# Weight work of the scan spread over other steps, the gate group computed with tokens on partitions, and the first quad's maxima reduced in pairs and written by engines

## The chip, the cores and the metric

The kernel runs on the 8 cores of one Trainium2 chip. Each core computes half of the rows (256 of 512 tokens) of one of four sequences; the cores exchange nothing. A core has five engines: TensorE (PE, with its weight loads as PEld), VectorE (DVE), ScalarE (ACT), GpSimd (POOL) and SyncE (SP), which here only starts DMAs. The metric is the time of one execution in device microseconds on the slowest core.

## The reference, cut to what matters

Two layers, each a gated cross layer and a gated feed-forward:

```python
x = x + tanh(g_xattn[0]) * ssm(ctx, layernorm(x), ...)              # selective scan, 16 states
x = x + tanh(g_ffn[0]) * ffn(layernorm(x), w_gate, w_up, w_down)
x = x + tanh(g_xattn[1]) * attention(layernorm(x), ctx, pos, pos, ...)   # 32 heads of 16, softmax
x = x + tanh(g_ffn[1]) * linear(layernorm(x), weight)
# ffn: activations quantised to 8 bits a token, weights to three values
gate = act_quant(x) @ weight_quant(w_gate).T ;  up = act_quant(x) @ weight_quant(w_up).T
out  = act_quant(fwht(silu(gate) * up)) @ weight_quant(w_down).T
```

`act_quant` scales each token by its largest absolute value; `weight_quant` divides by the mean absolute value, rounds and clips to -1, 0, 1; `fwht` is a Walsh-Hadamard transform over 2048 values.

## The kernel before, in words

The program is written by hand for each engine, in the order in which the engine runs it, with semaphores between them. It has these stages, one after the other (times of the profiled execution): projections and the set-up of the scan (to 44 us), the scan (to about 141), the first feed-forward with its gate stage (152.8 to 182), its `down` product, the queries (to 220.7), attention (to 292), and the last linear layer.

**Scan.** There are 16 blocks (`n`, one per state) of four steps (`e`), 64 steps `k` in all. In each block POOL multiplies the input (`drive`, L1496) and the states (`weigh_states`, L1504), two operations each; ACT makes two decay rows a step (L869, L881); DVE runs one scan a step (L1209), a weighing (L1159) and two small copies; PE turns, dots and sums. POOL's `drive(n + 1)` waits for the scans of block n - 1, its `weigh_states` for those of the block that it weighs. Beside this the weights of the feed-forward are made ternary in chunks: ACT sums absolute values (L802) and rounds (L807), DVE cuts a rounded chunk to bf16 (`cut_chunk`, L1186, 128x2048) and floors two chunks (`floor_piece`, L1192, 128x4096). Two tables say behind which step k an engine does which of it:

```python
spread_work(act_work, "round", GATE, (12, 14, 16, 18))
spread_work(dve_work, "cut", GATE, (14, 17, 19, 22))
spread_work(dve_work, "floor", GATE, (18, 25))
```

SP loads a piece of `down` when two gate chunks are cut, into the space they leave, and then, in the same queue, the last rows of the states.

**Gate stage.** Eight groups (four for each of two token tiles), each 512 hidden values of 128 tokens, hidden values on partitions. PE runs 16 products of 128x128 for gate and 16 for up (`hidden_group`, L591). The token's scale is a row there, so POOL (`sbc`), PE and ACT (`srep`, L948) first copy it to all partitions; DVE multiplies (`scale_gate`, L1272), ACT applies Silu (L956), DVE multiplies with up (`times_up`, L1278). Steps of the Hadamard transform follow on POOL (`fly_begin`) and DVE (`fly_second`, `fly_third`, `fly_group`, up to L1309) behind the groups, and PE does the rest of it in `hadamard` (L614), one for each token tile. 18 warming products (`keep_warm`, L402) stand ahead of the first.

**Attention.** Heads come in eight quads, each quad has four units (128 keys each), 32 units in all. For the softmax a score matrix is first computed only for its maxima: 64 products (`max_scores`, L688), each reduced by DVE (L1383). A quad's maxima are turned by PE (`move_maxima`, L697), split into a high and a low part by ACT (L999) and DVE (L1391) and written by two DMAs on POOL's queue (L1560) into two more rows of the queries, rows 96 and 97 of `qT`; the product that the exponential reads (L742) subtracts them so. Sixteen scores run ahead of the first unit; then each unit has two. Scores use banks 0 and 1 in turn: a score waits until the one before the last is reduced. In a unit PE runs a score, the weighing of the values two units back (`weigh`, L708), two products L742, a score, two more products; ACT then does one exponential of 128x1024 (L1014).

## Time and profile before

| | us |
|---|---|
| median of 3 runs (lowest to highest) | 310.21 (309.19 to 311.23) |
| the profiled execution | 309.0 |
| its span on the slowest core | 307.2 |
| busy: PE / DVE / ACT / POOL | 250.0 / 245.9 / 191.4 / 133.3 |
| granted TensorE clock, cores | 0.922 to 0.938 |

The busy times are sums over stages with different limits: what a change in one stage is worth is read from that stage, by what is waited for last there. Times in the rows count from the first instruction. A granted clock of 1.00 is 2.4 GHz and 0.50 is 1.2 GHz.

### The profile page before, as it was taken

What the parts mean: (1) busy time and instruction counts of PE and PEld (TensorE: products, weight loads), DVE (VectorE), ACT (ScalarE), POOL (GpSimd) and SP (SyncE); (2) the same over time, 40 slices, a digit from 0 to 9 for tenths busy, and PEclk for the clock granted to TensorE, in tenths of its full rate; (3) what the DMA queues carried; (4) which work ended last, traced back from release to release, by engine and by line L of the source; (5) the groups of instructions that cost most, each with busy time, mean ns of one, the idle gap of its engine ahead of it and who ended that gap; (6) DMA issues with size and microseconds to landing.
All of it is one profiled execution on the core that took longest, in us unless ns stands there. A gap on an engine that the chain in (4) does not pass through costs nothing.

```text
span 307.2 us, 4631 instructions; the slowest of 8 cores (303.6 to 307.2 us)
## 1 busy us (share of the span) xinstructions
PE 250.0 (81%) x1635; PEld 136.8 (45%) x1641; DVE 245.9 (80%) x424; ACT 191.4 (62%) x299; POOL 133.3 (43%) x134
## 2 busy tenths in 40 slices
PE   8986555865596848889799778887879999999994
PEld 3331543534343425544498566434313444455541
DVE  3496977999999997999897998645697888866574
ACT  2547888999879999997831103724503676776221
POOL 0016545997779999983139630010411111120010
PEclk9999675995789996999999999999975999999999
DMA  5993999507999612000635303774122200000001
GB/s 144 234 357 97 248 216 269 198 0 214 188 278 272 144 50 89 1 1 2 196 64 94 51 1 51 154 148 137 43 50 52 52 16 3 2 4 16 3 0 68
DMA packets 14123, 32.31 MB, mean 105 GB/s; under 512 B 2994, under 2 KB 3986, under 8 KB 13074
## 3 DMA queue, kind: packets, MB, share of 16 engines
q1 hardware_dynamic: 13380, 31.86, 40.9%
q8 instruction: 13, 0.21, 0.3%
q0 software_dynamic: 576, 0.10, 0.2%
q14 instruction: 10, 0.08, 0.1%
q10 hardware_dynamic: 144, 0.06, 0.1%
HBM read 26.57 MB, written 0.56 MB: 88 GB/s over the span
## 4 chain that ended last, share of the span: by engine, by line
PE 39%; DVE 24%; ACT 11%; POOL 11%; issue 7%; DMA 7%; SPq 1%; POOLq 0%; DVEq 0%
PE ps L708 6%; PE ps L742 6%; DMA work<-in_gate 5%; PE ps L688 5%; POOL rows_values L1504 4%; POOL work L1496 4%; PE ps L505 3%; DVE work L1383 2%; ACT ps L881 2%; ACT work L869 2%; PE ps L614 2%; PE ps L635 2%; ACT gate L802 2%; PE ps L402 2%; PE ps L720 2%
## 5 line engine op out<-in xcount | busy, mean ns | idle before, releaser
L1383 DVE TENSOR_REDUCE work<-ps 128x1 f32<-128x512 f32 x64 | 41.6, 686 | 10.5 <-PE ps L688 10.3
L1209 DVE TENSOR_TENSOR_SCAN shared<-ps,rows_values,work 128x256 f32<-128x256 f32 x64 | 46.0, 737 | 0.7 <-ACT ps L881 0.3
L1014 ACT ACTIVATE work<-ps 128x1024 f32<-128x1024 f32 x32 | 32.7, 1023 | 21.1 <-PE ps L742 20.7
L1504 POOL TENSOR_TENSOR rows_values<-shared,down 128x512 f32<-128x512 f32 x30 | 41.7, 1406 | 6.5 <-DVE shared L1209 6.5
L1496 POOL TENSOR_TENSOR work<-work,down 128x512 f32<-128x512 f32 x32 | 42.1, 1339 | 3.2 <-DVE work L1132 3.2
L485 PE MATMUL ps<-work,rows_t 128*32 128x128 f32 x256 | 12.5, 323 | 28.3 <-DVE work L1159 28.3
L505 PE MATMUL ps<-rows_values,ident_ones 128*128 128x512 f32 x64 | 33.1, 641 | 0.0
L881 ACT ACTIVATE ps<-work,packed 128x256 f32<-128x256 f32 x64 | 29.0, 462 | 5.5 <-DVE shared L1209 3.9
L869 ACT ACTIVATE work<-work,packed 128x256 f32<-128x256 f32 x64 | 31.1, 498 | 1.6 <-DVE work L1129 1.6
L688 PE MATMUL ps<-work 96*128 96x512 bf16 x64 | 26.7, 420 | 3.1 <-DVE work L1383 3.0
L1560 POOL DMA_DIRECT2D work<-work x16 | 8.1, 508 | 46.4 <-ACT work L999 41.2
L807 ACT ACTIVATE work<-work,packed,wrec 128x2048 f32<-128x2048 f32 x13 | 26.9, 2084 | 0.0
L402 PE MATMUL ps<-gate 128*128 128x512 bf16 x102 | 25.3, 402 | 1.4 <-DVE gate L1042 1.2
L485 PEld LDWEIGHTS ps<-work,rows_t 128*32 128x32 f32 x256 | 7.2, 124 | 40.4 <-DVE work L1159 37.3
L742 PE MATMUL ps<-work 98*128 98x256 bf16 x128 | 24.7, 286 | 0.0
L463 PE MATMUL ps<-ident_ones,work 128*128 128x128 f32 x128 | 22.7, 331 | 1.7 <-DVE rows_t L1142 1.7
L1457 POOL TENSOR_SCALAR small<-small 128x1 f32<-128x1 f32 (+1 forms) x7 | 1.6, 226 | 47.2 <-DVE small L1070 47.1
L708 PE MATMUL ps<-work,rows_values 128*32 128x256 f32 x256 | 20.9, 399 | 0.1
L463 PEld LDWEIGHTS ps<-ident_ones,work 128*128 128x128 f32 x128 | 17.8, 169 | 5.4 <-issue 3.5
L1159 DVE TENSOR_TENSOR work<-ps,work 128x1024 f32<-128x1024 f32 x16 | 19.3, 1206 | 0.1
L742 PEld LDWEIGHTS ps<-work 98*128 98x128 bf16 x128 | 10.5, 101 | 17.3 <-issue 12.4
L614 PE MATMUL ps<-shared,work 128*128 128x256 f32 x64 | 14.3, 382 | 3.7 <-DVE work L1309 3.7
(192 smaller groups left out, 488.3 us busy)
## 6 DMA issues: line engine op xcount, KB each, us to landing
work<-in_gate SPq DMA_DIRECT2D x2, 2048.0 KB, 16.0
down<-rows_hbm SPq DMA_DIRECT2D x8, 512.0 KB, 9.4
work<-in_up SPq DMA_DIRECT2D x2, 2048.0 KB, 18.4
work<-in_down SPq DMA_DIRECT2D x2, 2048.0 KB, 16.6
work<-work SPq DMA_DIRECT2D x48, 64.0 KB, 2.4
work<-work SPq DMA_DIRECT2D x46, 32.0 KB, 2.0
work<-in_ctx_kv SPq DMA_DIRECT2D x2, 512.0 KB, 5.6
work<-in_x_all SPq DMA_DIRECT2D x1, 1024.0 KB, 12.1
```

What stands on the lines that cost most here:

```text
L463: last = tr(ps[:, MOVED_BANK + t, e * P:(e + 1) * P], reach[:, n % 2, e, t * P:(t + 1) * P], ident)
L505: mm(ps[:, e // 2, :], ident, pair, start=n == 0, stop=n == DS - 1).then_inc(ysum, 1)
L688: mm(ps[:, n_max % 2, :], qT[0:KROWS, h, t * P:(t + 1) * P], kT[0:KROWS, h, :], start=True, stop=True).then_inc(st_max, 1)
L708: last = mm(ps[row:row + 32, 6, 0:SQ], vx[:, kt, at:at + 32], pt[:, unit % 4, j, :], start=kt == 0, stop=kt == UNITS - 1)
L742: last = mm(ps[:, slot + j // 2, (j % 2) * SQ:(j % 2 + 1) * SQ], kT[0:KROWS + 2, QUAD * q + j, v * P:(v + 1) * P], qT[0:KROWS + 2, QUAD * ...
L869: f(reach[:, n % 2, e, :], to_end[:, e, :], ACT.Exp, scale=a_neg[:, e, n:n + 1]).then_inc(reached, 1)
L881: f(decay(k), delta[:, 1, e, :], ACT.Exp, scale=a_neg[:, e, n:n + 1]).then_inc(da_ready, 1)
L1014: f(pt[:, unit % 4].rearrange("p j c -> p (j c)"), ps[:, 2 + 2 * (unit % 2):4 + 2 * (unit % 2), :].rearrange("p a c -> p (a c)"), ACT.Exp, ...
L1209: v.tensor_tensor_scan(hs[:, n % 2, e, :], decay(k), dbu[:, n % 2, e, :], starts[:, n % 2, e:e + 1], ALU.mult, ALU.add).then_inc(scan_done, 1)
L1383: v.tensor_reduce(mx[:, t, h:h + 1], ps[:, n_max % 2, :], AX.X, ALU.max).then_inc(max_done, 1)
L1496: g.tensor_tensor(dbu[:, n % 2, e:e + 2], du[:, 1, e:e + 2], spread(rows_of(n, 0)), ALU.mult).then_inc(dbu_done, 1)
L1504: g.tensor_tensor(prod[:, n % 2, e:e + 2], hs[:, n % 2, e:e + 2], spread(rows_of(n, 1)), ALU.mult).then_inc(prod_done, 1)
```

## The change

It has three parts. In the scan, the table for DVE moves: the four cuts and two floors of the gate weights go from steps 14 to 25 to steps 18 to 50, and the up weights shift by a few steps. In the gate stage, tokens are on partitions: the quantised tokens are the stationary operand and four products of 128x512 make a group, the token's scale becomes the per-partition scale of ACT's Silu, PE turns the result back by four f32 transposes and ACT copies them out; the replicated scale, `scale_gate` and the 18 warming products are gone. In attention, the first quad's eight scores are reduced in four pairs, their maxima go by eight products straight onto partitions 96 to 127 (each maximum broadcast to 32 columns), and ACT and DVE write rows 96 and 97 themselves, with no DMA; the row of ones under the low part becomes -1 for that quad. Ten scores in place of sixteen run ahead of the first unit, and units 0 to 5 have three. The second quad's turn moves from behind unit 0 to behind unit 1.

```diff
-GATE_BANKS = (0, 1, 6, 7)
+GATE_BANKS, TURNED_BANKS = (0, 1), (6, 7)
...
-PREFILL, FIRST_MOVE = 16, 9
+PAIRED, EXTRA_UNITS = QUAD, 6
...
-        spread_work(dve_work, "cut", GATE, (14, 17, 19, 22))
-        spread_work(dve_work, "floor", GATE, (18, 25))
-        spread_work(dve_work, "cut", UP, (38, 41))
-        spread_work(dve_work, "floor", UP, (43,))
+        spread_work(dve_work, "cut", GATE, (18, 22, 26, 30))
+        spread_work(dve_work, "floor", GATE, (34, 50))
+        spread_work(dve_work, "cut", UP, (38, 42))
+        spread_work(dve_work, "floor", UP, (46,))
...
+            def gate_group(i):
+
+                t, g = i // GROUPS, i % GROUPS
...
-                    pe.wait_ge(srep_ready, 1)
+                else:
+                    pe.wait_ge(silu_done, i - 1)
+                for k in range(4):
+                    blocks = gate16[:, k, :].rearrange("p (o c) -> p o c", c=P)[:, FOURS[g]::GROUPS, :]
+                    last = mm(ps[:, GATE_BANKS[i % 2], :], xqT[:, k, t * P:(t + 1) * P], blocks, start=k == 0, stop=k == 3)
+                last.then_inc(gate_ps, 1)
+
+            def up_group(i):
                 if i == 0:
                     pe.wait_ge(w_floored, 4)
                 if i >= 4:
                     pe.wait_ge(inter_done, i - 3)
                 hidden_group(2 + i % 4, up16, i).then_inc(up_ps, 1)
+
...
+                pe.wait_ge(silu_done, i + 1)
+                if i >= 2:
+                    pe.wait_ge(gate_turned, i - 1)
+                for a in range(GROUPS):
+                    last = tr(ps[:, TURNED_BANKS[i % 2], a * P:(a + 1) * P], sg[:, i % 2, a, :], ident)
+                last.then_inc(gate_moved, 1)
+
+            gate_group(0)
+            for i in range(OP):
+                if i + 1 < OP:
+                    gate_group(i + 1)
+                up_group(i)
+                turn_gate(i)
...
-            pe.wait_ge(gate_scaled, GROUPS + 1)
-            keep_warm(0, 18)
...
+            def paired_scores(h):
+
+                if h >= 3:
+                    pe.wait_ge(max_done, TQ * (h - 2))
+                for t in range(TQ):
+                    max_score(2 * (h % 3) + t)
...
+            def move_first_maxima():
+
+                pe.wait_ge(max_done, QUAD * TQ)
+                for h in range(QUAD):
+                    for t in range(TQ):
+                        last = mm(ps[KROWS:KROWS + 32, 6 + h // 2, (h % 2) * SQ + t * P:(h % 2) * SQ + (t + 1) * P],
+                                  mx[:, t, h:h + 1].broadcast_to([P, 32]), ident, start=True, stop=True)
+                last.then_inc(maxT_ps, 1)
...
-            max_scores(FIRST_MOVE)
-            move_maxima(0)
-            max_scores(PREFILL - FIRST_MOVE)
+            for h in range(PAIRED):
+                paired_scores(h)
+            max_scores(1)
+            move_first_maxima()
+            max_scores(1)
...
-                    if v == 0 and q + 1 < NQ:
+                    if unit < EXTRA_UNITS:
+                        max_scores(1)
+                    if v == (0 if q else 1) and q + 1 < NQ:
                         move_maxima(q + 1)
...
+            def activate_gate(i):
+                t = i // GROUPS
+                act.wait_ge(gate_ps, i + 1)
+                if i >= 2:
+                    act.wait_ge(gate_moved, i - 1)
+                f(sg[:, i % 2], ps[:, GATE_BANKS[i % 2], :].rearrange("p (a c) -> p a c", a=GROUPS), ACT.Silu,
+                  scale=adq[:, t:t + 1]).then_inc(silu_done, 1)
+
+            def copy_turned(i):
+                act.wait_ge(gate_moved, i + 1)
                 if i >= 2:
                     act.wait_ge(inter_done, i - 1)
-                f(sg[:, i % 2], gm[:, i % 2], ACT.Silu).then_inc(silu_done, 1)
+                f(turned[:, i % 2].rearrange("p a c -> p (a c)"), ps[:, TURNED_BANKS[i % 2], :], ACT.Copy).then_inc(gate_turned, 1)
...
+            def first_maxima_hi():
+                act.wait_ge(maxT_ps, 1)
+                rows = slice(KROWS, KROWS + 2)
+                f(first_hi[rows], ps[rows, 6:8, :].rearrange("p a (j c) -> p (a j) c", c=SQ), ACT.Copy, scale=-1.0).then_inc(mhi_done, 1)
...
-                dve.wait_ge(silu_done, i + 1)
                 dve.wait_ge(up_ps, i + 1)
+                dve.wait_ge(gate_turned, i + 1)
                 t, j = i // GROUPS, FOURS[i % GROUPS]
-                tt(fa[:, j::GROUPS, t * P:(t + 1) * P], group(2 + i % 4), sg[:, i % 2], ALU.mult).then_inc(inter_done, 1)
+                tt(fa[:, j::GROUPS, t * P:(t + 1) * P], group(2 + i % 4), turned[:, i % 2], ALU.mult).then_inc(inter_done, 1)
...
+            def reduce_pair(h):
+
+                nonlocal n_max
+                n_max += TQ
+                dve.wait_ge(st_max, n_max)
+                bank = 2 * (h % 3)
+                v.tensor_reduce(mx[:, :, h:h + 1], ps[:, bank:bank + TQ, :], AX.X, ALU.max).then_inc(max_done, TQ)
+
+            def first_maxima_lo():
+
+                dve.wait_ge(mhi_done, 1)
+                rows = slice(KROWS, KROWS + 2)
+                stt(qT[rows, 0:QUAD, :], ps[rows, 6:8, :].rearrange("p a (j c) -> p (a j) c", c=SQ), low_row[rows, :], first_hi[rows],
+                    ALU.mult, ALU.add).then_inc(mlo_done, 1)
...
-            reduce_scores(FIRST_MOVE + 1)
-            maxima_lo(0)
-            reduce_scores(PREFILL - FIRST_MOVE - 1)
+            for h in range(PAIRED):
+                reduce_pair(h)
+            reduce_scores(1)
+            first_maxima_lo()
+            reduce_scores(1)
             for q in range(NQ):
                 for w in range(UNITS):
-                    reduce_scores(2)
-                    if w == 1 and q + 1 < NQ:
+                    reduce_scores(3 if UNITS * q + w < EXTRA_UNITS else 2)
+                    if w == (1 if q else 2) and q + 1 < NQ:
                         maxima_lo(q + 1)
...
-            for q in range(NQ):
+            for q in range(1, NQ):
...
+        "low_row": (np.arange(P)[:, None] == KROWS + 1).astype(np.float32),
     }
+    max_rows = np.ones((2, H, S), np.float32)
+    max_rows[1, 0:QUAD] = -1
```

In the scan, DVE from step 13 on, before (L1209 is a scan, L1159 the weighing at a block's end, L1186 a cut, L1192 a floor):

```order
L1209 SCALAR_TENSOR_TENSOR shared<-ps,rows_values,work 128x256 x2
L1169 COPY rows_values<-ps 128x4
L1186 TENSOR_SCALAR gate<-work 128x2048
L1209 SCALAR_TENSOR_TENSOR shared<-ps,rows_values,work 128x256
L1159 TENSOR_TENSOR work<-ps,work 128x1024
L1209 SCALAR_TENSOR_TENSOR shared<-ps,rows_values,work 128x256
L1164 COPY rows_values<-ps 128x128
L1209 SCALAR_TENSOR_TENSOR shared<-ps,rows_values,work 128x256
L1186 TENSOR_SCALAR gate<-work 128x2048
L1209 SCALAR_TENSOR_TENSOR shared<-ps,rows_values,work 128x256
L1169 COPY rows_values<-ps 128x4
L1192 TENSOR_SCALAR gate<-gate 128x4096
```

The same place in the change (L1264 is a scan, L1214 the weighing, L1241 a cut):

```order
L1264 SCALAR_TENSOR_TENSOR shared<-ps,rows_values,work 128x256 x2
L1224 COPY rows_values<-ps 128x4
L1241 TENSOR_SCALAR gate<-work 128x2048
L1264 SCALAR_TENSOR_TENSOR shared<-ps,rows_values,work 128x256
L1214 TENSOR_TENSOR work<-ps,work 128x1024
L1264 SCALAR_TENSOR_TENSOR shared<-ps,rows_values,work 128x256
L1219 COPY rows_values<-ps 128x128
L1264 SCALAR_TENSOR_TENSOR shared<-ps,rows_values,work 128x256 x2
L1224 COPY rows_values<-ps 128x4
L1241 TENSOR_SCALAR gate<-work 128x2048
L1264 SCALAR_TENSOR_TENSOR shared<-ps,rows_values,work 128x256
L1214 TENSOR_TENSOR work<-ps,work 128x1024
```

The cut behind step 14 is gone; a cut now stands behind the third scan of a block, one to a block, where the block of steps 16 to 19 had two cuts and a floor.

In the gate stage, PE from the turned tokens on, before (L591 with `gate` or `up` is half a group, L575 the replicated scale):

```order
L575 MATMUL ps<-ident_ones,work 128x128 x2
L581 MATMUL ps<-ident,work 128x128 x8
L591 MATMUL ps<-work,gate 128x128 x16
L591 MATMUL ps<-work,up 128x128 x16
L591 MATMUL ps<-work,gate 128x128 x16
L591 MATMUL ps<-work,up 128x128 x16
L591 MATMUL ps<-work,gate 128x128 x16
```

In the change (L597 is a gate group, L585 an up group, L613 the transposes back):

```order
L575 MATMUL ps<-ident,work 128x128 x8
L597 MATMUL ps<-gate,work 128x512 x8
L585 MATMUL ps<-work,up 128x128 x16
L613 MATMUL ps<-ident_ones,work 128x128 x4
L597 MATMUL ps<-gate,work 128x512 x4
L585 MATMUL ps<-work,up 128x128 x16
L613 MATMUL ps<-ident_ones,work 128x128 x4
L597 MATMUL ps<-gate,work 128x512 x4
L585 MATMUL ps<-work,up 128x128 x16
```

The gate groups run one ahead, in a quarter of the instructions, and each up group is followed by four transposes of the gate group before.

In attention, PE from the first score on, before (L688 is a score, L697 the turn of a quad's maxima, L742 a product for the exponential, L708 a weighing):

```order
L688 MATMUL ps<-work 128x512 x9
L697 MATMUL ps<-ident_ones,work 4x128 x2
L688 MATMUL ps<-work 128x512 x8
L742 MATMUL ps<-work 128x256 x2
L688 MATMUL ps<-work 128x512
L742 MATMUL ps<-work 128x256 x2
L697 MATMUL ps<-ident_ones,work 4x128 x2
L688 MATMUL ps<-work 128x512
L742 MATMUL ps<-work 128x256 x2
```

In the change (L698 is a score, L720 the first quad's maxima, L728 a turn, L777 a product for the exponential):

```order
L698 MATMUL ps<-work 128x512 x9
L720 MATMUL ps<-ident_ones,work 32x128 x8
L698 MATMUL ps<-work 128x512 x2
L777 MATMUL ps<-work 128x256 x2
L698 MATMUL ps<-work 128x512
L777 MATMUL ps<-work 128x256 x2
L698 MATMUL ps<-work 128x512 x2
L777 MATMUL ps<-work 128x256 x2
L698 MATMUL ps<-work 128x512
L777 MATMUL ps<-work 128x256 x2
L698 MATMUL ps<-work 128x512
L728 MATMUL ps<-ident_ones,work 4x128 x2
```

DVE at the same place, before (L1383 reduces one score, L1391 makes the low part; above them the last steps of the queries):

```order
L1097 TENSOR_TENSOR work<-ps,work 128x256 x4
L1373 TENSOR_TENSOR work<-work 128x256 x4
L1383 TENSOR_REDUCE work<-ps 128x1 x10
L1391 SCALAR_TENSOR_TENSOR work<-ps,work 4x256
L1383 TENSOR_REDUCE work<-ps 128x1 x10
L1391 SCALAR_TENSOR_TENSOR work<-ps,work 4x256
```

In the change (L1436 reduces a pair, L1427 one score, L1442 fills the rows, L1450 makes the low part):

```order
L1417 TENSOR_TENSOR work<-work 128x256 x4
L1436 TENSOR_REDUCE work<-ps 128x2 x4
L1427 TENSOR_REDUCE work<-ps 128x1
L1442 SCALAR_TENSOR_TENSOR work<-ps,packed,work 2x1024
L1427 TENSOR_REDUCE work<-ps 128x1 x10
L1450 SCALAR_TENSOR_TENSOR work<-ps,work 4x256
L1427 TENSOR_REDUCE work<-ps 128x1 x9
L1450 SCALAR_TENSOR_TENSOR work<-ps,work 4x256
```

Six scores have moved from ahead of the first product to the units behind it: DVE's fill of the rows stands between the ninth and the tenth reduction, and the second quad's turn (L728) follows the sixteenth score at once, where two more stood ahead of it (L697).

## Rows read from the trace of the kernel before

**Rows 1.** Waits, 60 to 135 us: who waited for whom, total us, times, longest.

```profile
POOL rows_values L1504 <- DVE shared L1209: 5.8, 4, 1.8
ACT ps L881 <- DVE shared L1209: 3.9, 5, 1.6
```

**Rows 2.** Windows: length; PE, PEld, DVE, ACT, POOL busy; granted clock; DMA share, GB/s.

```profile
152.80:182.20 29.40, 25.60 (x306) 21.98 (x306) 27.10 (x40) 5.61 (x9) 17.98 (x20) 1.00 0.33 55
220.70:231.60 10.90, 7.69 (x21) 1.69 (x20) 10.25 (x17) 0.37 (x1) 1.44 (x3) 0.79 0.22 50
244.20:292.00 47.80, 47.75 (x394) 22.31 (x394) 34.62 (x53) 29.81 (x38) 5.05 (x11) 1.00 0.04 8
...
38.00:40.00 2.00, 2.00 (x15) 2.00 (x14) 1.81 (x3) 1.64 (x5) 0.19 (x2) 0.69 0.99 406
```

**Rows 3.** Timeline of the scan, DVE and POOL: start, us, engine, line, operation, shapes, count.

```profile
66.17 4.68 DVE L1186 TENSOR_SCALAR gate<-work 128x2048 bf16<-128x2048 f32 x1 [0.39 <-ACT work L807]
...
105.51 1.25 DVE L1186 TENSOR_SCALAR up<-work 128x2048 bf16<-128x2048 f32 x1
...
104.39 3.48 POOL L1496 TENSOR_TENSOR work<-work,down 128x512 f32<-128x512 f32 x2
...
110.31 3.48 POOL L1496 TENSOR_TENSOR work<-work,down 128x512 f32<-128x512 f32 x2
...
119.65 2.50 POOL L1504 TENSOR_TENSOR rows_values<-shared,down 128x512 f32<-128x512 f32 x2
...
124.57 2.53 POOL L1504 TENSOR_TENSOR rows_values<-shared,down 128x512 f32<-128x512 f32 x2
```

**Rows 4.** DMA issues: the pieces of `down`; count, KB each, us to landing.

```profile
work<-in_down SPq DMA_DIRECT2D x2, 2048.0 KB, 16.6
```

**Rows 5.** Groups by line, 152.8 to 182.2 us: busy us, mean ns, idle before.

```profile
L1272 DVE TENSOR_TENSOR work<-ps,work 128x512 f32<-128x512 f32 x8 | 5.4, 682 | 0.0
L956 ACT ACTIVATE work<-work 128x512 f32<-128x512 f32 x8 | 5.0, 631 | 16.9 <-DVE work L1272 16.9
```

**Rows 6.** Timeline of the gate stage, and two rows of transposes elsewhere.

```profile
35.72 3.62 PE L414 MATMUL ps<-ident_ones,work 128*128 128x128 f32 x16
...
122.49 1.09 PE L463 MATMUL ps<-ident_ones,work 128*128 128x128 f32 x8
...
152.82 1.05 PE L591 MATMUL ps<-work,gate 128*128 128x128 bf16 x16
...
166.55 0.67 DVE L1278 TENSOR_TENSOR work<-ps,work 128x512 f32<-128x512 f32 x1
...
167.45 3.83 PE L402 MATMUL ps<-gate 128*128 128x512 bf16 x17
...
181.46 0.69 DVE L1309 TENSOR_TENSOR work<-work 128x512 f32<-128x512 f32 x1
```

**Rows 7.** Timeline of attention's start, and two prices from elsewhere.

```profile
127.71 1.88 PE L505 MATMUL ps<-rows_values,ident_ones 128*128 128x512 f32 x4
...
182.06 2.35 DVE L1330 TENSOR_REDUCE small<-ps 128x1 f32<-128x1024 f32 x2
...
221.11 6.26 DVE L1383 TENSOR_REDUCE work<-ps 128x1 f32<-128x512 f32 x10 [2.60 <-PE ps L688]
...
227.97 0.51 POOL L1560 DMA_DIRECT2D work<-work  x1 [0.30 <-DVE work L1391]
...
231.60 0.63 PE L742 MATMUL ps<-work 98*128 98x256 bf16 x2
...
236.59 0.61 PE L742 MATMUL ps<-work 98*128 98x256 bf16 x2
...
237.74 1.02 ACT L1014 ACTIVATE work<-ps 128x1024 f32<-128x1024 f32 x1 [1.47 <-PE ps L742]
...
239.40 0.64 PE L708 MATMUL ps<-work,rows_values 128*32 128x256 f32 x8
...
244.16 1.02 ACT L1014 ACTIVATE work<-ps 128x1024 f32<-128x1024 f32 x1 [0.53 <-PE ps L742]
```

More of the change, by code:

```diff
@@ L152, in gated_layers @@
         xn, xq, xqT = f32(4, TQ, DM), b16(8, TQ, DM), b16(10, 4, SQ)
-        gm, sg = f32(12, 2, GROUPS, P), f32(16, 2, GROUPS, P)
-        srep, sbc = f32(20, SQ), f32(21, TQ, P)
+        turned, sg = f32(12, 2, GROUPS, P), f32(16, 2, GROUPS, P)
         fa, fb = f32(94, OT, SQ), f32(110, OT, SQ)
@@ L166, in gated_layers @@
         mx, mhi, mlo = f32(110, TQ, H), b16(111, 2, SQ), b16(112, 2, SQ)
-        inv_sums = f32(113, 2, SQ)
+        inv_sums, first_hi = f32(113, 2, SQ), b16(4, QUAD, SQ)
         pt, attnT = f32(4, 4, QUAD, SQ), f32(24, NQ, SQ)
@@ L570, in _ @@
             pe.wait_ge(later_loaded, 16 * (len(LATER_LOADS) + 1))
-            pe.wait_ge(sbc_ready, 1)
-            pe.wait_ge(vcopy, 2)
-            for t in range(TQ):
-                last = mm(ps[:, 4, t * P:(t + 1) * P], sbc[:, t, :], ident, start=True, stop=True)
-            last.then_inc(srep_ps, 1)
             pe.wait_ge(vcopy, T)
@@ L736, in _ @@
                         weigh(unit - 2)
-                    if v == 0:
-                        pe.wait_ge(max_rows, 32 * (q + 1))
+                    if v == 0 and q:
+                        pe.wait_ge(max_rows, 32 * q)
+                    elif v == 0:
+                        pe.wait_ge(mlo_done, 1)
                     if unit >= 2:
@@ L946, in _ @@
             round_chunk(DOWN, N_CHUNK[DOWN] - 1)
-            act.wait_ge(srep_ps, 1)
-            f(srep, ps[:, 4, 0:SQ], ACT.Copy).then_inc(srep_ready, 1)
             for t in range(TQ):
@@ L951, in _ @@
                 f(xqT[:, :, t * P:(t + 1) * P], bank16(t)[:, 0:4 * P].rearrange("p (k c) -> p k c", k=4), ACT.Copy).then_inc(xqT_ready, 1)
-            for i in range(OP):
-                act.wait_ge(gate_scaled, i + 1)
+            def activate_gate(i):
[7 more added lines that the diff above has]
+                act.wait_ge(gate_moved, i + 1)
                 if i >= 2:
                     act.wait_ge(inter_done, i - 1)
-                f(sg[:, i % 2], gm[:, i % 2], ACT.Silu).then_inc(silu_done, 1)
+                f(turned[:, i % 2].rearrange("p a c -> p (a c)"), ps[:, TURNED_BANKS[i % 2], :], ACT.Copy).then_inc(gate_turned, 1)
+            act.wait_ge(adq_ready, 1)
+            activate_gate(0)
+            for i in range(OP):
+                if i + 1 < OP:
+                    activate_gate(i + 1)
+                copy_turned(i)
             def quantise(t):
@@ L1003, in copy_out @@
                 f(attnT[:, q, :], ps[:, 6, 0:SQ], ACT.Copy).then_inc(o_copied, 1)
[L1005 removed]
+            first_maxima_hi()
             for q in range(NQ):
@@ L1016, in _ @@
                       scale=float(HD) ** -0.5).then_inc(exp_done, 1)
-                    if v == 0 and q + 1 < NQ:
+                    if v == (0 if q else 1) and q + 1 < NQ:
                         maxima_hi(q + 1)
@@ L1518, in _ @@
             own_deviations(1, 1, T + 1)
-            pool.wait_ge(adq_ready, 1)
-            g.tensor_tensor(sbc, ones.unsqueeze(1).broadcast_to([P, TQ, P]), adq.unsqueeze(2).broadcast_to([P, TQ, P]),
-                            ALU.mult).then_inc(sbc_ready, 1)
             def fly_begin(t, g):
@@ L1622, in lay_out @@
         "w_k": i["L1_xattn_Wkv"][:, :DM], "w_v": i["L1_xattn_Wkv"][:, DM:], "w_q": i["L1_xattn_Wq"], "w_out": w_out.reshape(-1, DM),
-        "ones16": np.ones((2, H * S)).astype(bf),
+        "ones16": max_rows.astype(bf),
     }
```

60 lines of the change are left out of this document (23 added, 37 removed).

## The prediction

> **What bounds the kernel now.** I read the page first (its forty slices, its chain and its costliest groups), then windows by stage, then the waits and the timeline of the three stages that the diff touches. No engine bounds the whole. In the scan stage (about 44 to 141 us) the chain passes from ScalarE (ACT) to VectorE (DVE) to GpSimd (POOL): the waits of 60 to 135 us show POOL idle for only 5.8 us behind DVE scans, and ACT for 3.9 us [rows 1]. So POOL and ACT both run close to the end of what they can do there. In the gate stage the windows show TensorE (PE) busy 25.6 of 29.4 us and DVE 27.1: PE does its sixteen groups early, then the fast Hadamard steps on DVE decide when the second `hadamard` can start [rows 2]. Ahead of the exponentials DVE is the bound, 10.25 of 10.9 us, with PE waiting and the granted clock at 0.79 on average, so half speed for a part of it; in the long attention loop PE is busy 47.75 of 47.8 us [rows 2].
>
> **Change 1: the weight work of the scan.** Each of 64 scan steps may carry a weight instruction on DVE (a cut or a floor, call it an item). Before, the four cuts and two floors of the gate weights sit at steps 14 to 25, three of them in the block of steps 16 to 19; after, nine blocks in a row (steps 18 to 50) carry one item each. Work is neither added nor removed. What changes is how it meets POOL. The first cut takes 4.68 us at 66.17 although a free one takes about 1.2 (the neighbouring one at 105.51 took 1.25): it stood behind POOL's back-to-back operations [rows 3]. In the other direction a POOL pair takes 2.50 us alone and 3.48 with an item beside it, and POOL's step from one block to the next is 124.57 - 119.65 = 4.92 us without an item and 110.31 - 104.39 = 5.92 with one: an item costs POOL 1.0 us [rows 3].
> POOL's 5.8 us of idle time, four waits, lie behind the stalled cut and the crowded block that follows it; in the block from 104.39 to 110.31, which has one item, POOL did not wait for DVE at all [rows 3], so one item a block fits the 5.92. So the idle time goes. Three of the nine items ran inside those gaps and cost POOL nothing; moved, they cost it 1.0 each. Net 5.8 - 3.0 = 2.8 us saved at the end of the scan. Bounds: ACT's own idle time allows at most 3.9 [rows 1]; nothing at all is left if two or three items wait one POOL operation (2.50 / 2 = 1.25 us) too long. SyncE's (SP's) queue waits for the second and the fourth cut before it loads the `down` pieces, and the last state rows stand behind them in that queue. The pieces land 16.6 us after issue [rows 4] and are summed from step 47 on, so they are in time; the state rows may come up to 2.3 us late if the piece ahead of them takes its full time. I take 2.8.
>
> The Trainium skill, "SBUF — State Buffer" (SBUF: two separate sides), says that DVE and POOL share one port pair by an exclusive lock, that the first to start holds it for its instruction, and that the other blocks. By that an item should wait at most for the one POOL operation in flight; the cut at 66.17 waited for more than two of them (4.68 - 1.2 = 3.5 us against 1.25) [rows 3]. By the page the first change saves its 2.8 surely; by the row it may not, which is a rival below.
>
> **Change 2: the gate group.** It removes eight scalings on DVE (0.68 us each, 5.4 in all, L1272 [rows 5]), the replicated scale (one small operation on POOL, two products, one copy) and 18 warming products. It adds to each of eight groups four f32 transposes on PE and one copy on ACT; ACT's Silu now reads PSUM (0.63 us as before [rows 5]). ACT then has 1.3 us per group: hidden. PE per group: the up half as before, (167.45 - 152.82) / 16 = 0.91 us; the gate half now four 128x512 products at 3.83 / 17 = 0.225, so 0.90; four transposes at 1.09 / 8 = 0.136, so 0.55 [rows 6]. Together 2.36 us in place of 1.83. PE becomes the pace of the first groups: the fifth `times_up` (group 4) can start at 152.82 + 0.90 + 5 x 2.36 + 0.63 (copy) + 0.15 (two hand-offs) = 166.3, before at 166.55 [rows 6]. From there DVE is busy without a gap as before: from 166.55 to 181.46 + 0.69 are 15.6 us with two scalings in them, so now 15.6 - 1.3 = 14.3, and the last Hadamard step ends at 180.6 in place of 182.15. Saved: 1.5 us. Of the 5.4 us taken off DVE, then, some 4 go into waiting for PE. Bounds: 5.4 saved if PE held nothing up; nothing if a transpose takes the 3.62 / 16 = 0.226 us that sixteen of them took at a lower clock [rows 6] (0.36 more per group, five groups). The 18 warming products filled PE's wait before the first `hadamard`; now PE ends its groups at about 172 and that `hadamard` can start at about 172, so no gap opens that they would have to fill.
>
> **Change 3: first maxima.** Before: eight scores reduced one by one from 221.11, ten in 6.26 us (0.62 apart), the quad's eighth done at 226.0; transposes, ACT, DVE, then two DMAs on POOL's queue, the second issued at 227.97 and landing about 2 us later, near 230. PE meanwhile worked through sixteen scores and started the first exponential's products at 231.60 [rows 7]. So the DMA that is removed was not what was waited for; the sixteen reductions were. After: four paired reductions, 2.35 / 2 = 1.17 us each [rows 7], done again at 226.0. Then one score (0.2), eight f32 products into one strip of 32 partitions: 16 passes of 128 columns, each a quarter of a 512-column pass, which takes (1.88 - 0.17) / 4 = 0.43 us [rows 7]: 1.7 us and 0.2 to drain, twice the 1.7 at half clock. ACT's copy of 2x1024 goes like its 128x1024 (1.02 [rows 7]), DVE's fill like its 1024 elements (1.17), hand-offs 0.1 each. First products at 230.6 at full clock, 232.4 at half. PE waits about 3 us for the pairs, and the granted clock fell already with the shorter waits of before (0.79 over the stretch [rows 2]); I take the middle, 231.5: nothing gained, nothing lost.
> What is lost is behind it. DVE stands still between the ninth reduction and its fill, and six reductions now run beside the exponentials. The second quad's transposes, now behind unit 1, need sixteen reductions: from 231.5 seven more at 0.62 end at 235.9; transposes, the next score and the weighing (0.64 [rows 7], more at half clock) lead to unit 2's products at about 237.4, before 236.59 [rows 7]: +0.8. Units 2 to 5 carry three scores. With two banks a loop closes: first score 0.21, weighing 0.6, two products 0.27, second score 0.21, 0.17 through the array, reduction 0.61, then the next unit's first score: 2.07 us a unit, against (244.16 - 237.74) / 4 = 1.6 before [rows 7]. Four units: +1.9, and 0.4 for the third quad's transposes, which wait for a reduction: +2.3. Change 3 costs 3.1 us. Bounds: at full clock and with DVE never waiting, nineteen reductions and two fills from 230.5 end about 0.5 us earlier than now; with half clock to the end of unit 1, +4. From unit 6 on the same scores stand in the same units, and PE's loop is as before.
>
> **Sum.** - 2.8 - 1.5 + 3.1 = - 1.2 us. The profiled execution took 309.0 us (span 307.2 and 1.8 around it), which is 1.2 under the median of the runs, 310.2. Against its own time the sum gives 307.8; against the median 309.0. Faster or slower by less than 1%, 3.1 us, is about what a measurement of this kernel cannot tell from no change.
>
> **Rivals.**
> A, faster: the granted clock stays up, or DVE is kept fed through the first six units. For it: DVE's load there would be three reductions, 1.9 us, which is less than 2.07. Against it: PE waits longer than before ahead of the exponentials, and it lost the clock then. Change 3 then gives - 0.5, the sum - 4.8: 305.4.
> B, slower: items miss their turn at the port. For it: the 4.68 us cut. Against it: the cut at 105.51 got in at the next boundary, with the same neighbours as most moved ones will have. Each miss delays DVE and then POOL by 1.25 us. One miss uses up the forecast; from four on the kernel is more than 1% slower; with five, - 1.2 + 6.3 = + 5.1: 315.3.
> C, the state rows come late: + 2.3, so + 1.1: 311.3.
> D, the clock falls in the gate stage, since a fifth or more of PE's time there is now transposes. The row speaks against it: sixteen f32 transposes alone, from 35.72 on, began at half clock and the clock was up again within 38 to 40 us, 0.69 on average [rows 2, 6]. If it fell, each group would take about twice as long, 8 x 2.3 = + 18 us: 327. The Trainium skill, "TensorE: Matmul & The Clock Gate" (Part 4: PE-mode transpose), has the rule behind D: transposes do not count as work for the clock as products do. The row disagrees with it for f32.
>
> **Chances.** Forecast 0.52 (its own range 306.9 to 311), A 0.28, B 0.13, C 0.05, D 0.02. Faster by over 1%: A, 0.28. Slower by over 1%: B and D, 0.15. Within 1%: 0.57. The range reaches from just under A to the forecast's upper bounds and C together, 305.0 to 312.5, and leaves out B and D.
>
> **What would show it.** Change 1: no DVE cut over 2.5 us, POOL's waits for scans under 1 us in place of 5.8, the scan's end 2.8 us earlier; a cut of 3 us or more is B. Change 2: groups 2.36 us apart on PE, ACT and PE at full clock, the last Hadamard step 1.5 us earlier relative to the first gate product. Change 3: first products of unit 0 as far behind the first reduction as now (10.5 us), units 2 to 5 about 2.07 us apart, DVE with gaps in them. The prediction is wrong if POOL still waits after the items are spread, if a transpose costs 0.2 us or more, or if units 2 to 5 keep 1.6 us.

## The result: 2.4% slower, and the profile after

The changed kernel takes 317.65 us (median of 4 runs, 316.92 to 318.05), the kernel before, run beside it, 310.35 (309.19 to 311.23): a ratio of 1.0239, interval 1.0213 to 1.0265. That is 7.3 us slower, where the forecast was 1.2 us faster. Some runs of a kernel hold half of the cores at a lower granted clock and take 3 to 8% longer; ratios, medians and differences below leave these out.

A few marks show where; the kernel's stages are the same on all eight cores. Medians over the cores, us (lowest to highest):

| stretch | before | after | forecast |
|---|---|---|---|
| scan: first scan of a step to the last one's end | 91.7 (90.8 to 93.1) | 92.0 (91.2 to 92.3) | -2.8 |
| gate stage: first gate product to the last Hadamard step's end | 29.33 (29.33 to 29.71) | 28.87 (28.02 to 29.70) | -1.5 |
| first reduction to first exponential | 12.43 | 12.48 | 0 |
| first exponential to the seventh | 10.70 | 18.44 | +3.1 |
| seventh exponential to the last | 40.4 | 40.3 | 0 |

In the gate stage four cores of the change take 28.0 us and four 29.7. So the first two parts brought little, and nearly 8 us were lost in one place, between the first exponential and the seventh, in units 0 to 5.

The windows of attention's start show what is different there. Of the kernel after, on its slowest core (columns as in [rows 2]: length; PE, PEld, DVE, ACT, POOL busy; granted clock; DMA):

```profile
221.00:227.00 6.00, 2.68 (x11) 0.77 (x9) 4.62 (x4) 0.00 (x0) 0.49 (x1) 0.86 0.22 50
227.00:233.00 6.00, 4.61 (x19) 2.79 (x18) 1.96 (x2) 1.02 (x1) 0.00 (x0) 0.50 0.24 54
233.00:238.00 5.00, 4.32 (x13) 1.28 (x13) 4.43 (x8) 1.91 (x2) 0.00 (x0) 0.50 0.23 51
238.00:243.00 5.00, 4.71 (x22) 1.48 (x26) 2.41 (x5) 1.54 (x3) 0.55 (x1) 0.50 0.24 53
243.00:249.00 6.00, 6.00 (x31) 1.88 (x24) 3.66 (x7) 1.53 (x2) 0.51 (x1) 0.50 0.17 38
249.00:255.00 6.00, 5.65 (x50) 2.34 (x52) 5.24 (x9) 3.43 (x6) 1.01 (x2) 0.99 0.01 1
```

The same stretches of the kernel before:

```profile
221.00:227.00 6.00, 3.90 (x13) 0.95 (x11) 5.86 (x10) 0.37 (x1) 0.08 (x1) 1.00 0.25 56
227.00:233.00 6.00, 4.89 (x13) 1.49 (x13) 5.46 (x10) 0.00 (x0) 1.06 (x2) 0.50 0.20 45
233.00:238.00 5.00, 5.00 (x28) 2.01 (x30) 3.16 (x6) 2.56 (x4) 1.01 (x2) 0.58 0.24 53
238.00:243.00 5.00, 5.00 (x52) 2.17 (x46) 4.06 (x7) 3.71 (x6) 0.50 (x1) 1.00 0.23 53
```

Both kernels lose the full clock while PE waits for reductions. Before, it is back by 238; after, it stays at half until 249. The timeline after shows at which wait it falls and what that costs (start, us, engine, line, shapes, count, and what the engine waited for); that the waits are the cause is tried below, by filling them:

```profile
221.81 4.62 DVE L1436 TENSOR_REDUCE work<-ps 128x2 f32<-128x1024 f32 x4 [2.89 <-PE ps L698]
226.48 0.61 PE L698 MATMUL ps<-work 96*128 96x512 bf16 x1 [2.79 <-DVE work L1436]
227.02 3.62 PE L720 MATMUL ps<-ident_ones,work 128*32 128x128 f32 x16
...
231.73 1.29 DVE L1442 SCALAR_TENSOR_TENSOR work<-ps,packed,work 2x1024 bf16<-2x1024 f32 x1 [3.91 <-ACT work L1048]
233.07 0.60 PE L777 MATMUL ps<-work 98*128 98x256 bf16 x2 [1.47 <-DVE work L1442]
...
238.29 0.59 PE L728 MATMUL ps<-ident_ones,work 128*4 128x128 f32 x2 [0.79 <-DVE work L1427]
...
241.75 1.02 ACT L1069 ACTIVATE work<-ps 128x1024 f32<-128x1024 f32 x1 [2.46 <-PE ps L777]
...
244.88 1.17 PE L698 MATMUL ps<-work 96*128 96x512 bf16 x2
245.12 1.02 ACT L1069 ACTIVATE work<-ps 128x1024 f32<-128x1024 f32 x1 [2.35 <-PE ps L777]
...
245.98 1.08 PE L739 MATMUL ps<-work,rows_values 128*32 128x256 f32 x8
```

PE waits 2.79 us for the four pairs and comes out of it at half clock: the sixteen passes that turn the maxima take 3.62 us and a weighing 1.08 (0.64 at full clock, [rows 7]). The third exponential comes at 241.75, after one more wait of PE (0.79 us, for the second quad's turn). From there a unit takes 245.12 - 241.75 = 3.37 us, and PE has no wait in it. At half clock, then, PE itself is the bound of a unit with three scores.

### The profile page after: what moved, and what is told of

Its sections match the earlier page's. It is cut to its first block, busy times and chain, and to the rows that moved or that the text cites. A ratio compares the mean times of both kernels' runs of the same rounds, so it can differ in the third digit from the quotient of the medians.

```text
span 316.1 us, 4492 instructions; the slowest of 8 cores (312.6 to 316.1 us)
## 1 busy us (share of the span) xinstructions
PE 260.8 (82%) x1569; PEld 139.3 (44%) x1569; DVE 240.5 (76%) x412; ACT 197.1 (62%) x306; POOL 132.1 (42%) x131
## 3 DMA queue, kind: packets, MB, share of 16 engines
q1 hardware_dynamic: 13380, 31.86, 40.4%
## 4 chain that ended last, share of the span: by engine, by line
PE 51%; DVE 24%; ACT 16%; issue 6%; POOL 1%; DVEq 0%; POOLq 0%
PE ps L739 6%; PE ps L777 6%; PE ps L698 5%; ACT work L844 4%; PE ps L401 4%; ACT work L906 4%; ACT ps L918 4%; DVE work L1214 3%; PE ps L462 2%; PE ps L629 2%; PE ps L650 2%; PE ps L484 2%; PE ps L597 2%; DVE shared L1264 2%; PE ps L751 2%
## 5 line engine op out<-in xcount | busy, mean ns | idle before, releaser
L1264 DVE TENSOR_TENSOR_SCAN shared<-ps,rows_values,work 128x256 f32<-128x256 f32 x64 | 46.0, 736 | 3.1 <-ACT ps L918 2.7
L1565 POOL TENSOR_TENSOR rows_values<-shared,down 128x512 f32<-128x512 f32 x30 | 43.7, 1470 | 4.2 <-DVE shared L1264 4.1
L1427 DVE TENSOR_REDUCE work<-ps 128x1 f32<-128x512 f32 x56 | 37.0, 686 | 11.1 <-PE ps L698 10.8
L1557 POOL TENSOR_TENSOR work<-work,down 128x512 f32<-128x512 f32 x32 | 41.1, 1305 | 3.1 <-DVE work L1187 3.1
L1618 POOL DMA_DIRECT2D work<-work x14 | 7.1, 509 | 55.9 <-ACT work L1054 47.3
L698 PE MATMUL ps<-work 96*128 96x512 bf16 x64 | 27.1, 446 | 3.8 <-DVE work L1436 3.3
L462 PE MATMUL ps<-ident_ones,work 128*128 128x128 f32 x128 | 23.9, 340 | 3.8 <-ACT work L906 2.1
L777 PE MATMUL ps<-work 98*128 98x256 bf16 x128 | 25.8, 297 | 1.5 <-DVE work L1442 1.5
L401 PE MATMUL ps<-gate 128*128 128x512 bf16 x89 | 23.1, 417 | 1.2 <-DVE gate L1097 1.2
L739 PE MATMUL ps<-work,rows_values 128*32 128x256 f32 x256 | 21.8, 414 | 0.1
L777 PEld LDWEIGHTS ps<-work 98*128 98x128 bf16 x128 | 10.6, 103 | 20.5 <-issue 13.2
L1214 DVE TENSOR_TENSOR work<-ps,work 128x1024 f32<-128x1024 f32 x16 | 19.2, 1202 | 0.1
L504 PEld LDWEIGHTS ps<-rows_values,ident_ones 128*128 128x128 f32 x64 | 13.0, 221 | 9.1 <-issue 8.7
```

The costliest lines, as they stand in the source:

```text
L462: last = tr(ps[:, MOVED_BANK + t, e * P:(e + 1) * P], reach[:, n % 2, e, t * P:(t + 1) * P], ident)
L504: mm(ps[:, e // 2, :], ident, pair, start=n == 0, stop=n == DS - 1).then_inc(ysum, 1)
L698: mm(ps[:, bank, :], qT[0:KROWS, h, t * P:(t + 1) * P], kT[0:KROWS, h, :], start=True, stop=True).then_inc(st_max, 1)
L739: last = mm(ps[row:row + 32, 6, 0:SQ], vx[:, kt, at:at + 32], pt[:, unit % 4, j, :], start=kt == 0, stop=kt == UNITS - 1)
L777: last = mm(ps[:, slot + j // 2, (j % 2) * SQ:(j % 2 + 1) * SQ], kT[0:KROWS + 2, QUAD * q + j, v * P:(v + 1) * P], qT[0:KROWS + 2, QUAD * ...
L1264: v.tensor_tensor_scan(hs[:, n % 2, e, :], decay(k), dbu[:, n % 2, e, :], starts[:, n % 2, e:e + 1], ALU.mult, ALU.add).then_inc(scan_done, 1)
```

## Experiments

Twelve kernels, each timed against the kernel before on the same chip. First the three parts, each alone on the kernel before.

**Scan's table alone.**

```diff
-spread_work(dve_work, "cut", GATE, (14, 17, 19, 22))
-spread_work(dve_work, "floor", GATE, (18, 25))
+spread_work(dve_work, "cut", GATE, (18, 22, 26, 30))
+spread_work(dve_work, "floor", GATE, (34, 50))
...
```

> The kernel before with the moved table of DVE's weight work alone. The theory that the saving was only eaten elsewhere: the scan ends 2.8 us earlier than in the kernel before, the time is 2 to 3 us less. The rival, which the trace of the change speaks for (VectorE's items now stand between the third and the fourth scan of nine blocks, and POOL still waits 3.6 us for scans): the scan takes as long as before, the time is within 1 us.

Ratio 0.9983 (0.9957 to 1.0009): the rival. The scan takes 92.0 us in place of 91.7. One reason is in the trace of the whole change, where POOL's second multiplication waits for a block's fourth scan, which now stands behind a floor:

```profile
97.79 1.27 POOL L1565 TENSOR_TENSOR rows_values<-shared,down 128x512 f32<-128x512 f32 x1
...
97.96 2.19 DVE L1247 TENSOR_SCALAR gate<-gate 128x4096 bf16<-128x4096 bf16 x1
100.07 0.74 DVE L1264 TENSOR_TENSOR_SCAN shared<-ps,rows_values,work 128x256 f32<-128x256 f32 x1
...
100.89 1.27 POOL L1565 TENSOR_TENSOR rows_values<-shared,down 128x512 f32<-128x512 f32 x1 [1.82 <-DVE shared L1264]
```

Another is in this run itself. On six of its eight cores the first moved cut takes 4.1 to 4.4 us, as the cut of [rows 3] did, and POOL then waits for the scan behind it. On the slowest core:

```profile
70.78 4.11 DVE L1186 TENSOR_SCALAR gate<-work 128x2048 bf16<-128x2048 f32 x1
...
75.63 1.27 POOL L1504 TENSOR_TENSOR rows_values<-shared,down 128x512 f32<-128x512 f32 x1 [1.82 <-DVE shared L1209]
```

So the moved table makes stalled cuts and waits of its own: POOL's waits for scans are 3.6 to 7.3 us here, with a median of 3.6.

The waits of the kernel before differ from core to core: the 5.8 us of [rows 1] are those of the slowest core and of one other. On three of the eight there are none, on one 2.7, and on two this row stands:

```profile
POOL rows_values L1504 <- DVE shared L1209: 2.1, 2, 1.8
```

Nor is a microsecond of these waits a microsecond of the scan: in the kernel before, the two cores with 5.8 us take 93.0 and 93.1 us for the scan, the three without any 90.8 to 91.2. By that comparison the 5.8 us cost about 2.

**The gate group alone.** (The diff is that of the section on the change, its gate part.)

> The kernel before with the gate group on tokens alone. The theory of a cold start: where the granted clock is down at the first gate product, the first gate product to the end of the last Hadamard step takes 29.7 us, about as before (29.3); where it stays up it takes 28.0. The time is then between 0 and 1.5 us less. The rival, that the tokens' layout costs something behind this stage as well: 1 us more than before or worse.

Ratio 0.9988 (0.9955 to 1.0021). The stage takes 28.0 us on five cores and 29.4 to 29.7 on three. Two cores of this run, the first products of the stage:

```profile
149.14 3.52 PE L597 MATMUL ps<-gate,work 128*128 128x512 bf16 x8
152.45 1.15 PE L585 MATMUL ps<-work,up 128*128 128x128 bf16 x16
...
150.96 1.89 PE L597 MATMUL ps<-gate,work 128*128 128x512 bf16 x8
152.69 1.06 PE L585 MATMUL ps<-work,up 128*128 128x128 bf16 x16
```

The first core's clock had fallen (0.54 from 149 to 152), the second's not. PE had waited 1.69 us in front on both: the small products of the replicated scale, which the change removes, had stood in that wait. That the wait is the cause is tried further below.

**Attention alone.**

> The kernel before with the first quad's maxima in pairs, written by engines, and three scores in units 0 to 5. If this part carries the loss, as the exponentials of the change say (the seventh comes 18.7 us behind the first, before 10.6): 7 to 9 us slower than the kernel before. If the loss comes from the parts together (an earlier stage that hands over a lower clock): under 4 us slower.

Ratio 1.0300 (1.0254 to 1.0345), 9.3 us. This part carries the whole loss: 0.9983 x 0.9988 x 1.0300 is 1.0270, against 1.0239 for all three together.

**Attention alone, TensorE's waits filled.**

```diff
             for h in range(PAIRED):
+                if h == PAIRED - 1:
+                    keep_warm(7, 2)
                 paired_scores(h)
+            keep_warm(7, 11)
             max_scores(1)
             move_first_maxima()
             max_scores(1)
+            keep_warm(4, 8)
```

`keep_warm(bank, n)` runs n products of 128x512 into a bank that nobody reads.

> As the run with attention's part alone, with TensorE's waits ahead of the first exponential filled by 21 products of 128x512 whose result nobody reads (2 ahead of the fourth pair, 11 behind it, 8 while the rows are filled). If the half clock makes the loss: the clock stays at 1.00 or comes back sooner, units 2 to 5 take 1.9 to 2.3 us each in place of 3.4, and 5 us or more of the loss come back. If the two banks of the scores make it (score, reduction, score in a row, whatever the clock): units 2 to 5 stay at 3 us or more and less than 2 us come back.

Ratio 1.0099 (1.0061 to 1.0137): some 6 of the 9.3 us are back. The clock stays up on all cores:

```profile
224.46 2.54 PE L402 MATMUL ps<-gate 128*128 128x512 bf16 x11
227.41 0.39 PE L685 MATMUL ps<-work 96*128 96x512 bf16 x1 [0.41 <-DVE work L1425]
227.73 1.93 PE L707 MATMUL ps<-ident_ones,work 128*32 128x128 f32 x16
...
238.37 1.02 ACT L1047 ACTIVATE work<-ps 128x1024 f32<-128x1024 f32 x1 [1.18 <-PE ps L768]
238.90 0.39 PE L685 MATMUL ps<-work 96*128 96x512 bf16 x1 [0.35 <-DVE work L1416]
...
240.65 1.02 ACT L1047 ACTIVATE work<-ps 128x1024 f32<-128x1024 f32 x1 [1.26 <-PE ps L768]
```

The sixteen passes now take 1.93 us, the first exponential comes 10.74 us behind the first reduction (12.43 before), and a unit takes 240.65 - 238.37 = 2.28. It waits in the score, for a bank to be reduced: at full clock the two banks are the bound, as the prediction had it, though with 2.07. From the first exponential to the seventh are 14.25 us, still 3.6 more than before.

**Ten scores ahead, alone.** One size changed in the kernel before, and the second quad's turn behind unit 1, as in the change; reductions one by one and the rows by DMA, as they were.

```diff
-PREFILL, FIRST_MOVE = 16, 9
+PREFILL, FIRST_MOVE, EXTRA_UNITS = 10, 9, 6
...
+                    if unit < EXTRA_UNITS:
+                        max_scores(1)
-                    reduce_scores(2)
+                    reduce_scores(3 if UNITS * q + w < EXTRA_UNITS else 2)
```

> The kernel before with one size changed: ten scores in place of sixteen ahead of the first unit, three in each of units 0 to 5, the second quad's turn behind unit 1; reductions one by one and the rows written by DMA as before. If the third score of a unit is what stalls (two banks, score, reduction, score in a row): units 2 to 5 take 2.3 us or more each at either clock, 5 us or more slower than the kernel before. If the stall belongs to the pairs and to the long f32 products that write the rows: under 2 us slower.

Ratio 1.0209 (1.0151 to 1.0267). The first exponential comes 1.8 us earlier behind the first reduction (10.67), and from there to the seventh are 18.86 us, as in the whole change. So neither the pairs nor the way in which the rows are written make the loss; six scores fewer ahead, and three in a unit, suffice. PE's wait is now one for the DMA, and it too ends at half clock:

```profile
230.83 0.61 PE L742 MATMUL ps<-work 98*128 98x256 bf16 x2 [2.92 <-DMA work<-work]
```

**Pairs and engines' rows kept, sixteen scores ahead.** The edit is one on attention's part alone.

```diff
-PAIRED, EXTRA_UNITS = QUAD, 6
+PAIRED, EXTRA_UNITS = QUAD, 0
...
             move_first_maxima()
-            max_scores(1)
+            max_scores(7)
...
-            reduce_scores(1)
+            reduce_scores(7)
```

> Attention's part with one size changed back: sixteen scores ahead of the first unit and two in each unit; pairs and rows written by engines stay. If the half clock alone makes the loss: it falls in the same place, since TensorE waits for the pairs as long, but units 2 to 5 at half clock carry one score less (0.43 us), and comes back sooner; 3 to 5 us slower than the kernel before. If the loss is the third score: within 2 us of the kernel before.

Ratio 1.0207 (1.0167 to 1.0246), more than either theory gave. From the first exponential to the seventh it is 11.69 us, so nearly all of that loss is gone; but the first exponential comes 16.95 us behind the first reduction, since six reductions now stand behind DVE's fill of the rows and PE runs their scores ahead of the first product:

```profile
233.61 1.21 PE L685 MATMUL ps<-work 96*128 96x512 bf16 x2 [2.62 <-DVE work L1412]
```

This run traded one loss for another; it doesn't show the price of the third score by itself.

**The kernel before, its own waits filled.**

```diff
-            max_scores(FIRST_MOVE)
-            move_maxima(0)
-            max_scores(PREFILL - FIRST_MOVE)
+            for k in range(PREFILL):
+                if k == FIRST_MOVE:
+                    move_maxima(0)
+                max_scores(1)
+                if k >= 2:
+                    keep_warm(6, 1)
```

> The kernel before with one product of 128x512 that nobody reads behind each of fourteen scores ahead of the first unit. If the clock falls because TensorE waits there, and the half clock of the stretch from 227 to 237 us costs time: it stays at 1.00 and the seventh exponential comes 1.5 to 2.5 us earlier behind the first reduction (22.8 us in the kernel before, median over the cores), 1 to 2.5 us faster. If VectorE's reductions are all that counts there: the same within 0.5 us.

Ratio 0.9891 (0.9819 to 0.9964). The clock stays at 1.00, and the seventh exponential comes 20.24 us behind the first reduction on every core (22.88 before):

```profile
227.00:233.00 6.00, 5.28 (x25) 1.60 (x24) 6.00 (x11) 1.06 (x2) 1.06 (x2) 1.00 0.23 51
233.00:238.00 5.00, 5.00 (x46) 2.23 (x45) 4.40 (x9) 3.27 (x4) 1.01 (x2) 1.00 0.24 53
```

So 2.6 us of the kernel before lay in its own half clock there. On the slowest core, whose rows these are, DVE is busy 6.00 of 6.00 us: with the clock up, the reductions are the bound.

**The gate part, seven more warming products ahead of it.** The edit is one on the gate group alone.

```diff
-            keep_warm(3, 16)
+            keep_warm(3, 23)
```

> The gate part alone with 23 in place of 16 warming products ahead of the quantised tokens' turn, so that TensorE's wait there (1.69 us) is filled. If that wait is what lets the clock fall on some cores: on all eight cores the first gate product to the end of the last Hadamard step takes 28.0 to 28.1 us, no core 29.7; the time is 0.5 to 1.3 us less than the gate part alone. If the clock falls for the four-product gate groups or the f32 transposes themselves: some cores still take 29 us or more.

All eight cores take 28.02 to 28.06 us, none 29.7; the whole kernel has a ratio of 0.9973 (0.9941 to 1.0005), 0.5 us below the gate part alone, which is within the intervals. On the slowest core:

```profile
153.00:160.00 7.00, 7.00 (x74) 5.14 (x73) 4.75 (x6) 4.43 (x7) 2.28 (x4) 1.00 0.35 56
```

**The helpful pieces together.** The gate group with its seven more warming products, and attention as in the kernel before with its waits filled, with the moved table of the scan and without it (the diffs are those above).

> Scan table and gate part of the change, attention as in the kernel before, with both sets of warming products (23 ahead of the gate stage, one behind each of fourteen scores). If what was measured for the parts adds up: 0.5 + 1.0 + 2.5, 3.5 to 4.5 us faster than the kernel before. If the parts hide behind one another: 2 us or less faster.

> As the run with all parts and both sets of warming products, but with the scan's table of the kernel before. If the moved table is worth nothing: the same time as with it, within 0.5 us, 3 to 4 us faster than the kernel before. If it is worth the 2.8 us of the prediction: 2 us or more slower than with it.

With the moved table 304.35 us, ratio 0.9840 (0.9794 to 0.9886); without it 305.56, 0.9872 (0.9836 to 0.9908). Both beat both kernels, by some 5 and 4 us against the kernel before; the ratios of the parts give 4.7 and 4.2. Whether the table is worth the 1.2 us between the two these intervals don't tell, and the marks don't show one (the scan takes 92.4 and 92.2 us).

**Items behind the fourth scan.**

```diff
-spread_work(dve_work, "cut", GATE, (18, 22, 26, 30))
-spread_work(dve_work, "floor", GATE, (34, 50))
+spread_work(dve_work, "cut", GATE, (19, 23, 27, 31))
+spread_work(dve_work, "floor", GATE, (35, 51))
...
```

> The moved table alone, but each item one step later, behind the fourth scan of its block in place of the third. If POOL waits because an item stands ahead of the block's fourth scan: POOL's waits for scans fall from 3.6 us to under 1, the scan ends 1 to 2 us earlier than with the items behind the third scan. If an item costs one wait wherever it stands: POOL waits 3 us or more, or the next block's scans are waited for in their place, and the time is within 0.5 us of the moved table's.

Ratio 1.0072 (1.0042 to 1.0102), and the scan takes 95.1 us: neither theory. On seven of eight cores the first cut takes 7 us or more; here, on the slowest:

```profile
70.43 2.50 POOL L1496 TENSOR_TENSOR work<-work,down 128x512 f32<-128x512 f32 x2
70.70 8.21 DVE L1186 TENSOR_SCALAR gate<-work 128x2048 bf16<-128x2048 f32 x1
72.88 2.51 POOL L1504 TENSOR_TENSOR rows_values<-shared,down 128x512 f32<-128x512 f32 x2
75.32 2.51 POOL L1496 TENSOR_TENSOR work<-work,down 128x512 f32<-128x512 f32 x2
78.83 1.21 DVE L1159 TENSOR_TENSOR work<-ps,work 128x1024 f32<-128x1024 f32 x1
```

A cut of some 1.2 us ends only when POOL runs out of work, six operations later. That is rival B at its strongest; at the places of the change the first cut took up to 4.4 us.

**The whole change, both sets of waits filled.** (The diffs are those of attention's filled waits and of the seven more warming products.)

> The change whole, with 21 products that nobody reads in TensorE's waits ahead of the first exponential and 23 in place of 16 ahead of the gate stage. If the half clock makes most of the loss and the two banks of the scores the rest: 5.5 to 7 us less than the change, 1 to 2 us more than the kernel before. If the clock is all: the kernel before's time less 3 us or better.

309.25 us, ratio 0.9996 (0.9969 to 1.0024), against the change's 1.0239: some 7.5 us less, more than expected. With the clock kept up in the two places the change takes as long as the kernel before. That kernel has a half-clock stretch of its own, though. The run with the helpful pieces and the moved table differs from this one in attention alone, with the waits filled in both: 304.35 us against 309.25, and 20.25 us from the first reduction to the seventh exponential against 25.00. At full clock, then, attention's part of the change costs some 4.8 us.

## Why the prediction was wrong

**The step that failed is the loss behind the first products in change 3: "+0.8" for unit 2 and, above all, "+2.3" for units 2 to 5 at 2.07 us each.** Both were worked out at full clock. The runs show half clock there until 249, and at half clock 3.37 us a unit on PE. From the third exponential to the seventh the change took 11.48 us against 6.42 before, 5.1 more where 2.3 had been forecast; from the first to the third 7.00 against 4.27, 2.7 more where 0.8 had been. Together that is 18.44 - 10.70 = 7.7 us, where 3.1 had been forecast. The mechanism priced, two banks in a loop, was there: with the clock up a unit took 2.28 (forecast 2.07), and in the run with all waits filled the seventh exponential came 25.00 us behind the first reduction in place of 22.88, 2.1 us later (forecast 3.1). The rest, 31.41 - 25.00 = 6.4 us, is the clock. Against the kernel before with its own waits filled (20.24) the loss at full clock is 4.8 us, so the loop was priced too low as well.

The bound beside it, "with half clock to the end of unit 1, +4", failed for the same reason: it had the clock back behind unit 1, about where it came back in the kernel before. The trace of before had what a better bound needs:

```profile
232.03 0.63 PE L688 MATMUL ps<-work 96*128 96x512 bf16 x1
232.45 0.63 PE L742 MATMUL ps<-work 98*128 98x256 bf16 x2
...
235.57 1.08 PE L708 MATMUL ps<-work,rows_values 128*32 128x256 f32 x8
```

At half clock its pairs of products and its scores start 0.43 us apart (231.60 [rows 7], 232.03, 232.45) and a weighing 1.0 before the next (235.57, 236.59 [rows 7]), so a unit of one weighing, two pairs and three scores is 1.0 + 5 x 0.43 = 3.2 us of PE, by this estimate; 3.37 was measured.

**The first products of change 3 came about as forecast, in part by luck**: 11.08 us behind the first reduction (10.23 to 11.27 over the cores) against 10.91 before. The two bounds were good: 9.5 us at full clock, where the run with attention's waits filled has 9.37, and 11.3 at half, where the slowest core has 11.26. That the middle of the two meant no loss rests on the kernel before losing its clock too; with its waits filled it has 9.92. The strip of sixteen passes took 1.93 at full clock (forecast 1.9) and 3.62 at half. The DMA was, as argued, not what was waited for before. Once only ten scores stand ahead it is, and even so it does better than the engines at the same clock: the first exponential comes at 10.67 us with the DMA and single reductions, at 12.48 with the engines and pairs, both after a fall of the clock.

**Change 1 failed too, by 2.8 us, at the step "so the idle time goes".** POOL's 5.8 us were a number of two cores; the eight have 0 to 5.8, with a median of 2.1. Spread items make waits of their own: in the change POOL waits 3.6 us on four cores, 1.8 on one and not at all on three. And the 5.8 us were taken at full value, while the cores that had them ended the scan only some 2 us behind those that had none. The sign "no DVE cut over 2.5 us" held on the slowest core, but one core of the change has a cut of 4.33 us, and with the table alone six of eight have one of 4.1 to 4.4: by the prediction's own sign that is rival B's stall. It didn't decide the time, as that run is no slower than the kernel before, which has cuts of 4.4 to 5.7 us on four cores; items one step later made one of 8.21 us. The Trainium skill, "SBUF — State Buffer" (SBUF: two separate sides), describes the lock of the shared ports as held for one instruction; that cut stood behind six operations of POOL, and the measurement decides. Rival C did not come: no wait for a DMA shows between 44 and 142 us of the change, on any core.

**Change 2 was right in its mechanism and in its size where the clock was up**: 29.33 to 28.03, so 1.3 us of the 1.5, with groups 2.20 us apart (forecast 2.36; transposes take 0.44, not 0.55). It missed that on four of the eight cores the clock falls at the start of the stage, which costs 1.7 us there. Rival D had the fall in the right stage with the wrong cause. The Trainium skill, "TensorE: Matmul & The Clock Gate" (Part 4: PE-mode transpose), has transposes not count for the clock as other products do. Here, with the wait filled and 0.44 us of transposes in each 2.20, all eight cores went through at the speed of the full clock (1.00 in the row of the warmed gate part); as products stand between, that row alone doesn't settle it, but with the f32 transposes of [rows 6] during which the clock rose, the case speaks against it.

**Rival A** said that the clock might stay up and the time be 305.4. It fell; when it was kept up by filled waits, the whole came to 309.25, since a unit with three scores still took 2.28 us and the scan's 2.8 us did not come.

## What to carry to other kernels

Where TensorE waits for another engine, price the stretch behind the wait at half clock too, to its end and not to where the old kernel recovered: here a longer wait cost more than itself. A few products that nobody reads, in a bank that is free, took back two thirds of the loss in attention (1.0300 to 1.0099) and made the untouched kernel 1.1% faster (0.9891); they are the cheaper experiment to make first. Fill the waits of the old kernel too before you compare: against the plain one the filled change looked free (0.9996), against the filled one it cost 4.8 us. Read a wait on all cores before you count on it; the slowest core's profile held waits that three others didn't have.

## What the runs showed of the hardware that was not expected

The clock stayed at half while PE was busy 6.00 of 6.00 us (243 to 249 in the windows after), and came back only at 249. Over the eight cores it was back for good 26.4 to 29.2 us behind the first reduction, in the kernel before 15.0 to 16.3; on five cores of the change it had come back once at 8.6 to 9.9 us and fallen again. The Trainium skill, "TensorE: Matmul & The Clock Gate" (Part 1: The HAM clock gate), has activity release the throttle; here it did so late, after a stretch that the rows show without a gap. Why it came back earlier in the kernel before (by 238) than in the change stays open.

A DVE cut of some 1.2 us took 8.21 us behind six back-to-back POOL operations, where the longest row that the prediction had was 4.68.
